# Moving the second half of a group of relus behind the next rounding in a three-sweep graph kernel

## The edit

In quarters 2 and 3 of the message, `relu2(.., 0)` stays behind the rounding of the first split pair, and `relu2(.., 1)` goes behind that of the second; the features' remainder on GpSimd goes from behind the pair with k = 3 to behind k = 5. For the last quarter's nodes, whose relus run in the neighbour sweep, the second half goes from behind unit 20 to behind unit 21. Nothing is added or left out.

```diff
@@ scalar, message quarters @@
                 hi1(v)
-                if v >= 2 * PAIRS and v == splits1[split_before(v // PAIRS * PAIRS)]:
-                    relu2(v // PAIRS - 2, 0)
-                    relu2(v // PAIRS - 2, 1)
+                nth = split1(v) - split_before(v // PAIRS * PAIRS)
+                if v >= 2 * PAIRS and nth < 2:
+                    relu2(v // PAIRS - 2, nth)
@@ scalar, neighbour sweep @@
-                if unit in (18, 20):
-                    relu2(QUARTERS - 1, (18, 20).index(unit))
+                if unit in (18, 21):
+                    relu2(QUARTERS - 1, (18, 21).index(unit))
@@ gpsimd, message quarters @@
-                if q >= 2 and k == 3:
+                if q >= 2 and k == 5:
                     lo_h2(q - 2)
```

## The computation

```python
def reference(x, adj, W, b):             # x 4096x128, adj 4096x4096, fp32
    h = relu(layernorm(x))
    msg = adj.T @ h
    inv_deg = 1.0 / adj.sum(axis=0)      # 0 where infinite
    x = x + msg * inv_deg[:, None]
    h = relu(layernorm(x))
    x1 = silu((adj @ h) @ W + b)
    x2 = silu((adj @ x1) @ W + b)
    return x + x2
```

## Baseline

| what | value |
|---|---|
| times of three runs | 626.95, 628.82, 629.8 us, median 628.82 |
| the profiled execution | 627.88 us, span 626.0 us |
| busy: TensorE matmul, VectorE, ScalarE, GpSimd | 609.9 (97%), 541.6 (87%), 345.3 (55%), 544.2 (87%) us |
| chain that ended last | PE 62%, POOL 17%, issue 8%, DVE 5%, DMA 4% of the span |
| transfers | 197.73 MB, mean 316 GB/s |

### One profiled run, no edit

One profiled execution on the slowest core, in us unless ns is written; L12 is line 12 of the kernel. 1 busy time (PEld: TensorE's weight loads), 2 busy tenths in 40 slices (PEclk: granted clock), 3 DMA queues, 4 the chain that ended last, 5 costly groups with the idle time before them and its releaser, 6 DMA issues.

```text
span 626.0 us, 6939 instructions
## 1 busy us (share of the span) xinstructions
PE 609.9 (97%) x2296; PEld 413.9 (66%) x2296; DVE 541.6 (87%) x558; ACT 345.3 (55%) x456; POOL 544.2 (87%) x281
## 2 busy tenths in 40 slices
PE   8989999999999999999999999999999999999996
PEld 5356666576556567667667667777677677677774
DVE  5899799777777999897998998997998998998991
ACT  2493776595272354756656646646555546455551
POOL 2599799499779588999999989997999999998991
PEclk9989999999999999999999999999999999999999
DMA  9998989888999899999999999909999999999961
GB/s 325 382 372 312 340 310 353 297 306 311 316 368 362 295 345 334 346 347 347 348 347 348 347 347 347 286 23 221 307 347 348 348 348 347 348 348 348 348 181 34
DMA packets 151492, 197.73 MB, mean 316 GB/s; under 512 B 5280, under 2 KB 134560, under 8 KB 151456
## 3 DMA queue, kind: packets, MB, share of 16 engines
q1 hardware_dynamic: 86176, 132.92, 63.8%
q10 hardware_dynamic: 65280, 64.36, 33.7%
HBM read 195.17 MB, written 2.10 MB: 315 GB/s over the span
## 4 chain that ended last, share of the span: by engine, by line
PE 62%; POOL 17%; issue 8%; DVE 5%; DMA 4%; ACT 1%; SPq 1%; ACTq 1%; POOLq 0%; DVEq 0%
PE dg L444 15%; PE dg L461 12%; PE dg L451 12%; PE dg L450 12%; POOL a_lo L855 11%; POOL at_lo L203 5%; PE m_ps L367 4%; DMA raw<-in_adj_dram 4%; PE m_ps L474 2%; DVE dg L699 2%; PE m_ps L372 1%; PE m_ps L373 1%; PE m_ps L387 1%; DVE turned L744 1%; SPq L328 1%
## 5 line engine op out<-in xcount | busy, mean ns | idle before, releaser
L203 POOL TENSOR_TENSOR at_lo<-turned,at_hi 128x1024 fp32r<-128x1024 f32 x152 | 359.1, 2412 | 27.0 <-ACT at_hi L584 26.9
L744 DVE STREAM_TRANSPOSE turned<-raw 128x1024 f32<-128x1024 f32 x216 | 257.7, 1221 | 20.2 <-PE dg L461 13.9
L584 ACT ACTIVATE at_hi<-turned 128x1024 fp32r<-128x1024 f32 x152 | 156.5, 1054 | 97.5 <-DVE turned L744 80.3
L855 POOL TENSOR_TENSOR a_lo<-raw,a_hi 128x1024 fp32r<-128x1024 f32 x62 | 145.9, 2386 | 21.4 <-ACT a_hi L542 21.4
L699 DVE TENSOR_TENSOR dg<-raw,dg 128x2048 f32<-128x2048 f32 x60 | 137.5, 2291 | 29.0 <-DMA raw<-in_adj_dram 27.2
L450 PE MATMUL dg<-at_hi,f_hi 128*128 128x512 f32 x384 | 152.5, 397 | 1.4 <-ACT at_hi L584 1.4
L451 PE MATMUL dg<-at_hi,f_lo 128*128 128x512 f32 x384 | 151.3, 394 | 0.0
L461 PE MATMUL dg<-at_lo,f_hi 128*128 128x512 f32 x384 | 144.9, 459 | 0.6 <-POOL at_lo L203 0.5
L367 PE MATMUL m_ps<-raw,h 128*128 128x512 f32 x264 | 118.1, 594 | 2.8 <-DMA raw<-in_adj_dram 1.4
L444 PE MATMUL dg<-turned,f_w 128*128 128x512 f32 x256 | 120.2, 592 | 0.0
L461 PEld LDWEIGHTS dg<-at_lo,f_hi 128*128 128x128 f32 x384 | 72.2, 188 | 42.0 <-issue 28.9
(11 more groups left out here) (55 smaller groups left out, 337.3 us busy)
## 6 DMA issues: line engine op xcount, KB each, us to landing
raw<-in_adj_dram SPq DMA_DIRECT2D x64, 1024.0 KB, 7.3
raw<-in_adj_dram ACTq DMA_DIRECT2D x122, 512.0 KB, 14.4
raw<-in_adj_dram SPq DMA_DIRECT2D x118, 512.0 KB, 12.7
out_dram<-x SPq DMA_DIRECT2D x12, 128.0 KB, 6.5
x_rows<-in_x_dram SPq DMA_DIRECT2D x2, 256.0 KB, 5.3
x_rows<-in_x_dram SPq DMA_DIRECT2D x1, 512.0 KB, 11.0
out_dram<-x SPq DMA_DIRECT2D x4, 64.0 KB, 1.9
out_dram<-x ACTq DMA_DIRECT2D x4, 64.0 KB, 2.0
```

Of the source, the lines that this page charges most:

```text
L203: return eng.tensor_tensor(at_lo[:, place(unit)], turned_tile(unit), at_hi[:, ring3(s)].bitcast(f32), ALU.subtract)
L584: act.activation(at_hi[:, ring3(s)], turned_tile(unit), ACT.Copy).then_inc(hi3_done, 1)
L744: dve.transpose(dst, src).then_inc(t3_done, 1)
L855: pool.tensor_tensor(a_lo[:, s % RING1], raw1[:, v % RAW1, i], a_hi[:, s % RING1].bitcast(f32), ALU.subtract).then_inc(lo1_done, 1)
```

## On the chip

Change in run time: -0.28%.

| kernel | median us | lowest to highest | runs |
|---|---|---|---|
| before | 628.82 | 626.39 to 630.87 | 13 |
| changed | 626.88 | 624.99 to 628.21 | 13 |

The ratio of changed to before is 0.9972, with a 95% interval of 0.9959 to 0.9985: 1.8 us (0.28% of 628.82) faster, between 0.9 and 2.6 us.

The account below looks back on a forecast made before the run. TensorE, busy 97% of the span, was taken as the bound. Message quarters' 1.2 to 2 us plus the neighbour sweep's 0.3 gave 1.5 to 2.3 us off 628.8: 627.0 us, between 624.8 and 629.2.

Parts of the forecast that it names:

- The main cause: Message quarters: rounding ahead of half the relus starts 2.2 us earlier, ending GpSimd's 1.21 us idle; 1.2 to 2 us.
- TensorE's 1.5 us of waits for roundings: Message quarters, mostly the last: TensorE's 1.5 us waiting for roundings should vanish, the same gain as buffers freed earlier.
- The bound from TensorE's waits: 109 to 280 us: little more than TensorE's 3.4 us of waits, plus late transfers hidden in its busy time, can return.
- The features' remainder behind one more pair: Message quarters, GpSimd: moving this 1.82 us work frees one pair's buffer 3.0 us earlier, following ones 1.2 us earlier.
- The neighbour sweep: Late relu half behind unit 21: of TensorE's 1.4 us wait for its rounding, only about 0.3 us is gained.
- The way to a slower kernel: Moved relus delay third rounding and unit 23, GpSimd loses its gain, loads collide; 2.2 us returns as wait, 630.5 us.

## Afterwards

### Why the prediction was right, and where it was wrong

The time was forecast as 627.0 us, between 624.8 and 629.2; it was 626.88 us, a gain of 1.8 us where 1.5 to 2.3 were expected. The total was right, in part by luck. For the message quarters 1.2 to 2 us was counted, and they gave 2.0; but that is a larger gain in a quarter that the forecast did not take its numbers from (with the relus alone moved 3.1 us), less what the later place of the features' remainder, which was to help, gave back.

**The main cause: right in kind, in the wrong quarter.** The gain comes from GpSimd's earlier start on the second split pair, because a rounding of ScalarE no longer stands behind 2.2 us of relus. The message quarters' part of the change alone gave 626.9 us, all of it. The forecast took its numbers from the last of the four message quarters (GpSimd idle 1.21 us). But the relus moved in the third quarter alone gave 626.01 us, a ratio of 0.9957 (0.994 to 0.9973), and moved in the last alone 627.92 us, 0.9987 (0.9967 to 1.0007). In the third quarter GpSimd's idle time had been 3.26 us, in part since a copy of nodes (1.7 us) stands on ScalarE between the relus and the rounding there, and it fell to 1.06. Where only the relus were moved, GpSimd's remainders end earlier, SyncE's queue, which waits for them to reuse a buffer, issues a load ahead of the last quarter 9.0 instead of 7.4 us before the message copy, and the last quarter is fed earlier: its first remainder started 3.5 us after the copy instead of 5.9, and the quarter took 52.8 us instead of 55.4. In the changed kernel itself that issue came only 0.4 us earlier, and the last quarter's first remainder no earlier (6.15 and 5.56 us after the copy, against 5.93 us before and 4.72 in a second trace with the message quarters of before): there the traces show the third quarter's 0.6 us and not the rest.

**TensorE's 1.5 us of waits for roundings: the step failed.** They were to vanish. In the changed kernel's two traces they were 1.7 and 0.7 us, at later pairs, whose roundings waited for transfers, and GpSimd had a new idle time of 1.85 and 1.5 us for such a rounding. With the relus moved in the last quarter alone they were 1.3 us, and the kernel gained 0.8 us, not clear of nothing. Nor is 1.5 us a fixed price: with only the neighbour sweep changed, and so the same message quarters as before, the waits were 0.2 us in a trace in which the last quarter's first split pair landed 1.2 us earlier after the message copy, while TensorE reached the second 10.7 to 10.8 us after it in both. They were gone only where the relus were moved and the loads came earliest. So in the last quarter these waits depend on when the loads land; that a removed wait comes back at the next pair is how the traces read, and not shown by a run of its own.

**The bound from TensorE's waits looked at the wrong rows.** The forecast held that little more than the 3.4 us of matmul waits could come back, plus what is hidden in TensorE's modelled busy time by late transfers. The gain stayed within that, but the only part of it that every trace shows, 0.6 us, is in none of those waits, and what was hidden was GpSimd's lateness: the third quarter fell from 51.88 to 51.29 us, while the matmul row was full in both. What went were waits of weight loads for GpSimd's remainders, 2.1 us in six waits from 115 to 168 us before and 0.5 us in two after. The Trainium skill, in "Perfetto Trace Analysis", section "Identifying the Most-Contended Engine", says that the busy share of matmuls is a poor measure of how near TensorE is to its peak, and names its share of peak FLOPs and the busy share of the weight loads instead. The trace agrees: in the kernel before, weight loads were busy for 66% of the span where matmuls were for 97%, and the gap that mattered was in their rows.

**The features' remainder behind one more pair: an expected gain that was none.** It was to free one buffer 3.0 us earlier and the following ones 1.2 us earlier. In the last quarter it did: the third pair's remainder was done at 188.3 us instead of 191.3, the fourth's at 194.8 instead of 196.0, and 0.2 us of each is that the first began that much earlier. But in the third quarter it left GpSimd idle for 1.22 us before the third pair, a place that the remainder would have filled. With the relus moved and this line left as it was, GpSimd ended the third quarter's pairs 46.9 us after the message copy, against 48.0 to 48.4 with it, and the kernel took 625.47 us, a ratio of 0.995 (0.9937 to 0.9964), against 626.9 us, 0.9968 (0.9951 to 0.9985). The intervals overlap; nine of twelve runs with this line moved lay above all six without it, so that it costs something is likely, and the 1.4 us between the medians is an estimate.

**The neighbour sweep: right in mechanism, its small term not seen.** Of TensorE's 1.4 us wait for a rounding in the neighbour sweep, only 0.3 us was to be gained, since GpSimd was the next to be late. Moved alone, this part gave a ratio of 1.0004 (0.9994 to 1.0015), 628.59 us; the 1.4 us went, and waits for GpSimd grew from 0.5 to 1.2 us. The stretch from the last message copy to the first neighbour copy took 50.68 to 50.69 us in all three traces with this part, and 50.55 to 50.74 us in the five without. The interval allows the 0.3 us, and nothing shows it.

**The way to a slower kernel did not come about, but part of it was seen.** The moved half of the relus was to delay the third rounding, GpSimd was to lose there what it had gained, and 2.2 us was to come back as a wait, for 630.5 us (628.8 and 2.2 make 631.0; no term accounts for the other 0.5). The third rounding of the third quarter was in fact late for GpSimd (the 1.22 us above); it gave back a part of the 2.2 us that had been won there, not all of it.

**What stays open.** Of the 1.8 us, 0.6 is seen in every trace, as the shorter third quarter. The rest must lie in the last quarter, since from its message copy to the end all eight traces took 402.3 to 402.6 us; that it comes from an earlier feed is shown only where the relus alone were moved. For the changed kernel it is not: the last quarter scatters from 54.8 to 56.2 us in three traces without the change in the third quarter and from 55.0 to 55.9 in three with the change's message part, so single traces do not show it (both profiled executions of the changed kernel lay above its median). Open too is whether the move in the last quarter costs something by itself: it lets ScalarE issue a transfer for the neighbour sweep 2.4 us earlier, between SyncE's loads, and no run separates that.

### What to carry to other kernels

When one engine prepares tiles for another, side work belongs behind the tile that the next engine is about to need, and a consumer's own side work belongs where it would wait anyway: count the idle time in front of each tile, in every repetition of the stage, before choosing one. A wait of the bottleneck engine that is removed in a stage paced by transfers can come back at the next tile; here the larger gain came from buffers freed earlier in the stage before. Do not take such a wait from one trace: here it was 1.5 us in one and 0.2 us in another with the same program up to there. Read the waits of TensorE's weight loads as well as those of its matmuls, and time a stage from milestone to milestone.

### What the runs showed of the hardware

TensorE's matmul row can be full while a stage still has time to give: 51.96 of 52 us busy at a granted clock of 1.00, in a quarter that took 51.88 us in the traces with five or six short waits of weight loads for GpSimd and 51.29 to 51.30 us in those with one or two. And the lengths of stages differ in how steady they are: the third quarter repeated within 0.01 us in each of the two groups of traces, while the last, in which the DMA engines' mean busy share was 0.98 and 0.99, took 55.86 and 54.97 us in two executions of the same kernel. In the third quarter that share was 0.88 to 0.93. The last quarter's length did not go with TensorE's clock either: in the trace with only the neighbour sweep changed its granted clock was 0.91 on average between 180 and 200 us, so for a part of it the lower of its two levels (1.2 of 2.4 GHz), after TensorE had been busy for all of the 12 us before at 1.00, and the quarter took 54.84 us, where it took 55.35 us in another with the same message quarters and a clock of 1.00 throughout.
